# A first-layer expert stage in float16 halves: three products per factor pair, the weights split during the recurrence

## The edit

The first layer's expert products become three float16 products of halves (high x high, low x high, high x low), as in the recurrence. The halves of all experts' weights are made once, during turns 4 to 19 of the recurrence: 32 units of 1024 columns are loaded raw, cut into four pieces each, scaled and rounded by ACT (high), completed by DVE (low), and stored to a DRAM buffer `w0_parts` from which the tiles load them. The halves of the turned rows are made by DVE, those of the hidden slices by ACT (high) and DVE (low). The last three downs of a tile are issued between the first ups of the next one (`LAG0 = 3`), the two tiles' sums lie in banks 4 and 5, and W1 and W2 have semaphores of their own. Some semaphores elsewhere are merged.

```diff
+        w0_parts = nc.dram_tensor("w0_parts", [E, P, 2, 2, 2 * UNIT], F16, kind="Internal").ap()
+        SPLIT_AT = {s: i for i, s in enumerate((0, 1, 2, 3, 9, 10, 11, 13))}
...
@@ SP @@
-            def load_expert(i, e):
-                sp.dma_start(w0_up[i], ...)
-                sp.dma_start(w0_down[i], ...)
-                column(b0_up[:, i], ...)
-                sp.dma_start(b0_row[:, i], ...)
+            def load_up(i, e):
+                sp.dma_start(w0[i][:, 0], w0_parts...[:, one, 0]).then_inc(w0_loaded[i], 16)
+                sp.dma_start(b0_up[:, i], b0_cols...).then_inc(w0_loaded[i], 16)
+            def load_down(i, e):
+                sp.dma_start(w0[i][:, 1], w0_parts...[:, one, 1]).then_inc(w0_down_loaded[i], 16)
+                sp.dma_start(b0_row[:, i], t["L0_ffn_b2"][one].partition_broadcast(P)).then_inc(w0_down_loaded[i], 16)
+            def load_unit(u):
+                if u >= 2:
+                    sp.wait_ge(wsplit, NSPLIT + (u - 1) * PIECES)
+                sp.dma_start(raw_unit[:, u % 2], raw_of(u)).then_inc(w0_loaded[u % 2], 16)
+            def store_unit(u):
+                sp.wait_ge(wsplit, NSPLIT + (u + 1) * PIECES)
+                sp.dma_start(w0_parts[e, :, h, :, ...], split_unit[:, u % 2]).then_inc(split_stored[u % 2], 16)
...
+            for c in range(NMAX):
+                zero_chunk(0, c)
+            zero_rest(0)
+            load_unit(0)
+            column(b0_all[:], t["L0_ffn_b1"].rearrange("e (f p) -> p e f", p=P)).then_inc(w0_down_loaded[0], 16)
+            sp.wait_ge(w0_down_loaded[0], 16)
+            sp.dma_start(b0_cols.rearrange("e p f -> p e f"), b0_all[:]).then_inc(w0_down_loaded[1], 16)
+            for u in range(UNITS):
+                if u + 1 < UNITS:
+                    load_unit(u + 1)
+                if u < NMAX:
+                    zero_chunk(1, u)
+                store_unit(u)
+            zero_rest(1)
...
@@ SP, load_tile @@
                 load_rows(0, i, n)
+                e = sp.value_load(etab[0:1, 0, bass.ds(n, 1)], min_val=0, max_val=E - 1)
                 if wait:
+                    sp.wait_ge(ffn[0]["act_hid"], n * F0 - F0 + RING)
+                load_up(i, e)
+                if wait:
                     sp.wait_ge(ffn[0]["out_free"], n)
-                load_expert(i, sp.value_load(...))
+                load_down(i, e)
...
@@ ACT @@
+            def split_high(i):
+                act.wait_ge(w0_loaded[u % 2], (u // 2 + 1) * 16)
+                if u >= 2:
+                    act.wait_ge(split_stored[u % 2], u // 2 * 16)
+                nc.scalar.mul(split_unit[:, u % 2, 0, c], raw_unit[:, u % 2, c], WSCALE).then_inc(wsplit_high, 1)
...
                     nc.scalar.activation(even(mix_plus[:])..., ACT.Tanh, scale=1.0 / GSCALE).then_inc(c_ready, 1)
+                    piece = pieces_of(it, s)
+                    if piece is not None:
+                        split_high(piece)
...
                     act.wait_ge(S["up_psum"], count + 1)
+                    act.wait_ge(S["hid_ready"], count + 1)
+                    nc.scalar.activation(hid_full[:, f % RING], banks[f % RING][:, 0:ET], ACT.Gelu, ...).then_inc(S["act_hid"], 1)
+                    act.wait_ge(S["act_hid"], count + 1 + RING)
                     act.wait_ge(S["hid_used"], count + 1)
-                    nc.scalar.activation(hid0[:, f], ..., ACT.Gelu, ...).then_inc(S["hid_ready"], 1)
+                    nc.scalar.mul(hid_pair[:, f, 0], hid_full[:, f % RING], HSCALE).then_inc(hid_high, 1)
...
@@ DVE, in a step of the recurrence, behind h_low @@
+                    if piece is not None:
+                        split_low(piece)
...
+            def split_low(i):
+                dve.wait_ge(wsplit_high, 4 + i + 1)
+                V.scalar_tensor_tensor(split_unit[:, u % 2, 1, c], raw_unit[:, u % 2, c], WSCALE, split_unit[:, u % 2, 0, c],
+                                       ALU.mult, ALU.subtract).then_inc(wsplit, 1)
...
@@ DVE, a tile @@
+                    V.tensor_scalar(high, banks[6][:], HSCALE, None, ALU.mult).then_inc(xgT_high, 1)
+                    V.scalar_tensor_tensor(low, banks[6][:], HSCALE, high, ALU.mult, ALU.subtract).then_inc(xgT_ready, 1)
...
+            def hidden_low(n, f):
+                dve.wait_ge(hid_high, n * F0 + f + 1)
+                V.scalar_tensor_tensor(hid_pair[:, f, 1], hid_full[:, f % RING], HSCALE, hid_pair[:, f, 0], ...)
+            def wide_tile(n, n2, x, take):
+                for f in range(LAG0):
+                    hidden_low(n, f)
+                if take != "first":
+                    tile_out(0, n - 1, n2 - (x % 2 == 0), (x - 1) % 4, take == "early")
+                hidden_low(n, LAG0)
+                if take != "last":
+                    take_rows(0, n + 1, (x + 1) % 4)
+                for f in range(LAG0 + 1, F0):
+                    hidden_low(n, f)
...
@@ PE @@
+            PARTS = ((0, 0), (1, 0), (0, 1))
+            def expert_up(i, n, f):
+                pe.wait_ge(S["act_hid"], n * F0 + f + 1)
+                for k in range(KD):
+                    for w, x in PARTS:
+                        last = nc.tensor.matmul(banks[f % RING][:, 0:ET], w0_up[i][:, w, k, f * P:(f + 1) * P], xgT_pair[:, i, x, k], ...)
+            def expert_down(i, n, h):
+                pe.wait_ge(hid_high, n * F0 + h + 1)
+                for w, x in PARTS:
+                    if x:
+                        pe.wait_ge(S["hid_ready"], n * F0 + h + 1 + RING)
+                    for m in range(ES):
+                        last = nc.tensor.matmul(banks[4 + i][:, m * D:(m + 1) * D], hid_pair[:, h, x, half_of(m)], w0_down[i][:, w, h], ...)
+            def expert_tile(i, n, n2, before, following):
+                for f in range(F0):
+                    expert_up(i, n, f)
+                    if f == LAG0 + 1 and following:
+                        turn_tile(0, 1 - i, n2 + i)
+                    if f == LAG0:
+                        pe.wait_ge(w0_down_loaded[i], DOWN0 + n2 * 32 + 32)
+                        if before:
+                            pe.wait_ge(S["out_free"], n)
+                    if f >= LAG0:
+                        expert_down(i, n, f - LAG0)
+                    elif before:
+                        expert_down(1 - i, n - 1, F0 - LAG0 + f)
```

More of the change, by code:

```diff
@@ L331, in build_program @@
         MOVED = 32 * NBLK // GRING
+        UP3 = NET * F0 + NET * FE
+        READY3 = UP3 + RING
+        USED3 = UP3 + F0
+        OUT3 = 2 * NET
         SENT = NSUB * 2 * 16
@@ L339, in build_program @@
         LAG = 2
+        LAG0 = 3
         def cols(j, n=TILE):
@@ L360, in build_program, with pieces_of @@
         NSPLIT = 4 + 1
+        PIECES = UNIT // PIECE
+        UNITS = E * 4
+        SPLIT_TURN = 4
+        UP0_LOADED = 16 * UNITS // 2
+        DOWN0 = 16
+        SPLIT_AT = {s: i for i, s in enumerate((0, 1, 2, 3, 9, 10, 11, 13))}
+        def pieces_of(it, s):
+            i = (it - SPLIT_TURN) * len(SPLIT_AT) + SPLIT_AT.get(s, 0)
+            return i if s in SPLIT_AT and it >= SPLIT_TURN and i < UNITS * PIECES else None
         XFIRST = B // 2
@@ L444, in _ @@
                 sp.wait_ge(moved[q], MOVED)
+            sp.wait_ge(w0_down_loaded[1], DOWN0)
+            for i in range(2):
+                sp.wait_ge(split_stored[i], 16 * UNITS // 2)
             for i in range(2):
@@ L1277, in tile_out, with wide_tiles, narrow_tiles @@
                     ins.then_inc(weighted, 1)
[L1279 to L1285, removed]
-                    for x in range(4):
-                        take_rows(l, n4 * 4 + x + 1, (x + 1) % 4)
-                        tile_out(l, n4 * 4 + x, n4 * 2 + x // 2, x, False)
+            def wide_tile(n, n2, x, take):
[8 more added lines that the diff above has]
+                    hidden_low(n, f)
+            def wide_tiles():
+                take_rows(0, 0, 0)
+                for n in range(4):
+                    wide_tile(n, n // 2, n, ("first", "early", "early", "")[n])
+                with dve.Fori(1, NET // 4) as n4:
+                    for x in range(4):
+                        wide_tile(n4 * 4 + x, n4 * 2 + x // 2, x, "")
+                for n in range(NET // 4 * 4, NET):
+                    wide_tile(n, n // 2, n % 4, "" if n + 1 < NET else "last")
+                tile_out(0, NET - 1, (NET - 1) // 2, (NET - 1) % 4, False)
+            def narrow_tiles():
+                take_rows(1, 0, 0)
+                with dve.Fori(0, NET // 4) as n4:
+                    for x in range(4):
+                        take_rows(1, n4 * 4 + x + 1, (x + 1) % 4)
+                        tile_out(1, n4 * 4 + x, n4 * 2 + x // 2, x, False)
                 for n in range(NET // 4 * 4, NET):
                     if n + 1 < NET:
-                        take_rows(l, n + 1, (n + 1) % 4)
-                    tile_out(l, n, n // 2, n % 4, False)
+                        take_rows(1, n + 1, (n + 1) % 4)
+                    tile_out(1, n, n // 2, n % 4, False)
```

(41 more changed lines are left out.)

148 lines of the change are left out of this document (86 added, 62 removed).

## What the kernel has to compute

```python
# cond: a gated recurrence over 512 steps, state (8, 256)
z = sigmoid([x_t, h] @ Wz + bz); r = sigmoid([x_t, h] @ Wr + br)
cand = tanh([x_t, r * h] @ Wh + bh)
h = (1 - z) * h + z * cand            # every 4th step: h = tanh(h @ Wp + bp)

# ffn: 8 experts, each token uses its top 2
h = gelu(flat @ W1e + b1e)            # W1e (256, 1024)
out = h @ W2e + b2e                   # W2e (1024, 256)
acc = acc + out * we[:, None]
```

## Where the time went without the edit

| what | us |
|---|---|
| median of three runs | 2954.55 |
| lowest and highest | 2951.35, 2956.36 |
| span of the profiled execution | 2997.5 |
| PE busy in the span | 2730.5 |
| expert stage, first product to last | about 1340.6 to 1898.4 |

### Profiler output for the unedited kernel

How to read it: one execution, slowest core, us unless ns; L and a number is a source line. 1 busy time by engine, 2 the same in 40 slices (tenths; PEclk the granted TensorE clock), 3 DMA queues, 4 the chain that set the end, 5 groups by cost and what they waited for, 6 DMA issues and landing times.

```text
span 2997.5 us, 72143 instructions
## 1 busy us (share of the span) xinstructions
PE 2730.5 (91%) x27894; PEld 2097.5 (70%) x27894; DVE 1442.7 (48%) x7469; ACT 872.4 (29%) x2760; POOL 410.8 (14%) x481
## 2 busy tenths in 40 slices
PE   7998888898888888869999999799997999999987
PEld 5776777777777777758888888555784333378476
DVE  5665656666666566651111111366543566662632
ACT  2222222222222222222232222111353333353532
POOL 1001000000000000001111111133342000000533
PEclk9999999999999999999999999899998999989999
DMA  9992000000001000026656666521344231000123
GB/s 316 386 359 84 10 10 10 8 8 10 10 10 38 10 10 6 10 92 197 193 185 199 203 191 185 167 87 59 102 139 154 106 126 76 26 0 0 39 87 102
DMA packets 219802, 300.66 MB, mean 100 GB/s; under 512 B 58072, under 2 KB 161088, under 8 KB 218112
## 3 DMA queue, kind: packets, MB, share of 16 engines
q1 hardware_dynamic: 200256, 246.16, 25.1%
q0 software_dynamic: 17344, 48.78, 4.5%
q10 hardware_dynamic: 1920, 1.84, 0.2%
HBM read 169.69 MB, written 127.04 MB: 99 GB/s over the span
## 4 chain that ended last, share of the span: by engine, by line
PE 80%; DVE 9%; ACT 5%; issue 4%; DMA 1%; another core or an unknown queue 0%; POOL 0%; SPq 0%; POOLq 0%; DVEq 0%; ACTq 0%
PE bank L1675 20%; PE bank L1843 9%; PE bank L1855 9%; PE bank L1662 8%; ACT gate_r L718 3%; DVE rhpart L1158 3%; PE bank L1927 3%; PE bank L2028 3%; PE bank L2072 3%; PE bank L2144 2%; PE bank L1978 2%; PE bank L1989 2%; PE bank L2236 2%; PE bank L2248 2%; PE bank L2121 2%
## 5 line engine op out<-in xcount | busy, mean ns | idle before, releaser
L1675 PE MATMUL bank<-h_high,WB 128*128 128x8 f16 x9216 | 418.7, 169 | 67.7 <-DVE h_high L1174 35.1
L1675 PEld LDWEIGHTS bank<-h_high,WB 128*128 128x128 f16 x9216 | 338.9, 105 | 173.6 <-DVE h_high L1174 85.6
L1675 PE MATMUL bank<-rhpart,WB 128*128 128x8 f16 x6144 | 288.2, 171 | 85.9 <-DVE rhpart L1158 85.8
L1675 PEld LDWEIGHTS bank<-rhpart,WB 128*128 128x128 f16 x6144 | 242.6, 106 | 131.5 <-DVE rhpart L1158 128.9
L1843 PE MATMUL bank<-WA,WB 128*128 128x256 f32 x1248 | 309.8, 381 | 5.5 <-DMA WA<-in_L_ffn_b 5.5
L1855 PE MATMUL bank<-WB,hid 128*128 128x256 f32 x1248 | 313.8, 379 | 0.0
L1675 PE MATMUL bank<-h_low,WB 128*128 128x8 f16 x4608 | 298.6, 171 | 0.2
L1662 PE MATMUL bank<-XT,WB 128*128 128x128 f32 x768 | 295.3, 482 | 0.0
L1843 PEld LDWEIGHTS bank<-WA,WB 128*128 128x128 f32 x1248 | 238.5, 191 | 38.8 <-issue 5.9
L767 ACT ACTIVATE hid<-bank,b_up 128x256 f32<-128x256 f32 x312 | 148.0, 475 | 395.0 <-PE bank L1843 393.7
L1855 PEld LDWEIGHTS bank<-WB,hid 128*128 128x128 f32 x1248 | 234.2, 190 | 30.3
(11 more groups left out here) (361 smaller groups left out, 4176.1 us busy)
## 6 DMA issues: line engine op xcount, KB each, us to landing
WB<-in_L_ffn_w SPq DMA_DIRECT2D x78, 1024.0 KB, 7.2
tile_rows<-WA SPq DMA_DIRECT2D x32, 2176.0 KB, 20.6
WA<-tile_rows SPq DMA_DIRECT2D x78, 272.0 KB
GB<-gates SPq DMA_DIRECT2D x8, 2048.0 KB
WA<-expert_rows SPq DMA_DIRECT2D x16, 512.0 KB
WB<-expert_rows SPq DMA_DIRECT2D x16, 512.0 KB
WA<-in_L_ffn_b SPq DMA_DIRECT2D x40, 128.0 KB, 8.2
picked_out<-WA SPq DMA_DIRECT2D x2, 2048.0 KB
```

Source lines behind the costliest of these rows:

```text
L1675: last = nc.tensor.matmul(bank[:, m * width + s * B:m * width + (s + 1) * B], wpart[:, g, w, k, m * P:(m + 1) * P], part[a][:, k * B:(k + ...
```

## A guess before measuring

PE was taken to bound the expert stage. From 2954.55 us, 129.9 for shorter tiles and 3 at the start were subtracted, 1.6 for the recurrence added: 2823.3, stated as 2823, range 2806 to 2875.

## Measured

The edit saved 4.5% of the run time.

The changed kernel takes 2822.56 us (2821.06 to 2823.04), the kernel before, measured beside it, 2954.86: a ratio of 0.9552, 95% interval 0.9538 to 0.9565, or 132.3 us less. The forecast was 2823, inside 2806 to 2875.

The account below looks back on a forecast made before the run.

Parts of the forecast that it names:

- PE bounds the stage, and only its work shortens it: Expert stage: PE work alone fills a tile; 14.25 us becomes 10.92, over 39 tiles a gain of 129.9 us.
- The load hides: Expert products on PE: float16 weight loads hide, so a 256-column product steps by 0.109 us, bounds 0.107 and 0.141.
- ACT and DVE keep up: Expert tile: with the added multiplies and lows ACT needs 7.2 us, perhaps 8, DVE 6.2; both fit in 10.9.
- Latency 3.1 us under 3.9: Expert tile, up to down: ACT and DVE latency 1.3 + 1.8 = 3.1 us, under six runs' 3.9; PE should not wait.
- SP and the DMAs: Expert tile's loads: DMA engines at 82% or less, W1 in time; cost 0, up to 1.5 us a tile if not.
- the two reasons for worry: Expert tile's loads: SP's b2 issue of 4.06 us delaying W1 by 1 us, and DMA engines at 82%.
- The start: Expert stage's first ups: gated only by W1 and b1, no longer b2; gain between 0 and 5, taken as 3 us.
- The recurrence: 128 weight pieces fit its gaps; only step 0 is some 0.1 us late, 16 times: 1.6 us lost, bounds 0 and 61.
- The sum's base: Whole kernel: PE time saved is subtracted in us, from 2954.55 for the forecast, from 2997.5 for a span.
- Rival B: Each expert slice: ACT's multiply needs another table than gelu, two loads of 1.283 us; 513 us more, about 3468; chance 3%.
- C: Expert tiles: loads become the bound, W1 issued 1.4 us late; a tile of 12.2 us, 51 us back, 2873; chance 8%.
- D: Recurrence: weight pieces don't fit the steps, 0.1 to 0.4 us each, 13 to 51 us, 2834 to 2872; chance 10%.

Follow-up runs that it names:

- the halves: Changed kernel with each up product cut into two of 128 columns, so every weight load stands twice: 2823.83 us, 11.04 us a tile.
- the common gate: Changed kernel with the ups of a tile waiting for W2 and b2 too, as one semaphore made them before: 2860.82 us, 11.83 us a tile.
- the routed steps: Changed kernel with a turn's eight weight pieces at steps 0 to 7 instead of 0 to 3, 9 to 11 and 13: 2831.57 us.

## Looking back

### Why the prediction was right, point by point

- **PE bounds the stage, and only its work shortens it.** Shown: 10.92 us a tile as forecast, steps of 0.109, 130.3 us measured for a term of 129.9; with fewer products the tile got shorter at once, with more records of the same columns it grew by only 0.12 us. The 0.4 over the term lies in the stage's first products, where the granted clock begins at 0.50 (1.2 GHz) in both kernels and is 1.00 behind them: before, 12 records took 4.41 us there, at 0.64 on the mean, where 2.59 are usual; now 24 take 4.09, at 0.67, where they would step through in 24 x 0.109 = 2.62.
- **The load hides.** The main unknown, bounded by 0.107 and 0.141, was taken from the float32 stream, where a load recorded at 0.191 left no trace in a step of 0.2155. Shown right by the halves.
- **ACT and DVE keep up.** ACT is busy 201.71 of 300 us, 7.3 a tile (forecast 7.2, or 8 with its waits), DVE 165.09, 6.0 a tile (forecast 6.2). Right.
- **Latency 3.1 us under 3.9.** The verdict was right, the size was not: 2.4. That the early ups buy it ("this is what the order of `wide_tile` and the early ups buy") and that a lag of two would not do were wrong: both can be undone at no cost. The sum put one behind the other what ACT and DVE do side by side.
- **SP and the DMAs.** No wait in the changed kernel, right, but only with W1 released early and both semaphores apart; of the two reasons for worry one was void. The b2 issue of 4.06 us had stood behind the four-byte column of b1 and W2's pieces of 1 KB; the change takes away both, and it is 0.33. Which of the two had made it was not separated. DMA share 78%, forecast 82% or less.
- **The start.** 3 us forecast, 3.3 measured, its cause shown by the common gate. The 7.84 us that the prediction calls a wait of PE are b2's way from issue to landing; PE itself was idle for 5.5 of them.
- **The recurrence.** 1.6 us forecast, 0.9 measured, which can't be told from nothing. The step that was to be 0.1 us late, step 0 of turns 4 to 19, takes 2.207 us on the mean against 2.180 before: 0.4 us in all, for the reason seen with the routed steps. That pieces cost where the gap is taken is shown by the routed steps.
- **The sum's base.** Subtracting in us from the median and not from the first span was right: the stage is the same in both executions of the kernel before that were profiled (557.8 and 557.2 us), while the first one's recurrence was 39 us too long. The span near 2866 named beside it was wrong for that: it is 2821.1.
- **How near it came.** The terms hold to 0.4, 0.3 and about 1 us. That the whole lies 0.4 us from the median measured is luck beyond that, since executions of one kernel differ by 2 to 5 us. The prediction's own range, 2808 to 2835, does not follow from its bounds either; they give about 2812 to 2838.

Rival B has its row: nine table loads, none between gelu and multiply. C did not occur, and would have in part with either loading order undone (11.37 and 11.83 us a tile, where C had 12.2). D did not occur; with the pieces at routed steps it costs 9 us.

### What to carry to other kernels

Where one engine fills a stage without a gap, count its records, price the new ones by the step between neighbours of the nearest stream (not by their length, and not by a pair at a burst's beginning). Here the sum came out within 1% of the measured term (129.9 for 130.3). Where several engines pass work on, do not add up their lengths: see in a timeline which of them run side by side. A shorter stage makes old load orders visible: what had slack before (here one semaphore for four loads, a load released by the output) should be undone one at a time on the new kernel to see which part carries the gain and which is idle. A profile whose span is well over the median of the runs should be taken once more before stages are compared.

### What was not expected of the hardware

An issue can stand for what went out ahead of it: behind b1's 1024 pieces of four bytes and W2's of 1 KB that of b2 stood 4.06 us, without either 0.33, though the DMA engines are busier then (78% for 63%); which of the two made it was not separated. And a float16 product with its own weight load steps at 0.055 us for 128 columns and at 0.109 for 256; three of the latter (0.327) cost less than a float32 product's two records (0.431), by a quarter.
